# Two statistics blocks in other steps of the attention, and a signal of its own for the last expert's gate product

**Profile.** How to read it: one execution, slowest core, us unless ns; L and a number is a source line. 1 busy time by engine, 2 the same in 40 slices (tenths; PEclk the granted TensorE clock), 3 DMA queues, 4 the chain that set the end, 5 groups by cost and what they waited for, 6 DMA issues and landing times. The chain is left out here.

```text
span 1725.9 us, 25574 instructions
## 1 busy us (share of the span) xinstructions
PE 1630.6 (94%) x9280; PEld 1383.8 (80%) x9280; DVE 1212.9 (70%) x2669; ACT 736.3 (43%) x1447; POOL 543.0 (31%) x443
## 2 busy tenths in 40 slices
PE   7999989989999999999979999999989999999996
PEld 4688878878878888867867888888768788989895
DVE  6877677765445656646797999999867935666663
ACT  3333333434333334435426666666521324454442
POOL 2100020000000002332434666666400024777764
PEclk9999999999999999999999999999999999999998
DMA  6000000000010010031115222232141125666653
GB/s 226 4 1 1 1 1 1 1 25 25 0 50 1 1 13 13 19 107 55 33 50 204 66 77 77 79 90 79 58 160 50 49 64 151 147 152 158 140 120 37
DMA packets 80248, 111.55 MB, mean 65 GB/s; under 512 B 15982, under 2 KB 60154, under 8 KB 79868
## 3 DMA queue, kind: packets, MB, share of 16 engines
q1 hardware_dynamic: 66172, 91.43, 16.6%
q0 software_dynamic: 12288, 17.31, 5.6%
q10 hardware_dynamic: 1664, 1.18, 0.2%
HBM read 81.59 MB, written 27.68 MB: 63 GB/s over the span
## 5 line engine op out<-in xcount | busy, mean ns | idle before, releaser
L3037 POOL DMA_INDIRECT out<-k_eo,idx x64 | 117.2, 1832 | 75.4 <-DVE k_eo L3129 60.7
L1926 POOL DMA_INDIRECT k_xe<-rows_dram,idx x64 | 82.5, 1288 | 179.0 <-DVE idx L2970 140.7
L1759 PE MATMUL d_pO<-d_sp,d_raw 128*128 128x257 f32 x512 | 114.6, 380 | 3.4 <-DVE x L1211 3.3
L1759 PEld LDWEIGHTS d_pO<-d_sp,d_raw 128*128 128x128 f32 x512 | 95.7, 189 | 17.8 <-DVE x L1211 4.1
L537 ACT ACTIVATE b_p<-b_pS,b_nmax 128x2048 f32<-128x2048 f32 (+14 forms) x32 | 40.6, 1270 | 142.0 <-DVE b_nmax L678 142.0
L61 PE MATMUL b_pO<-b_vh,b_ph 128*128 128x256 f32 x302 | 87.9, 291 | 4.7 <-DVE b_pl L660 4.6
L62 PE MATMUL b_pO<-b_vh,b_pl 128*128 128x256 f32 x302 | 85.5, 283 | 0.0
L63 PE MATMUL b_pO<-b_vl,b_ph 128*128 128x256 f32 x302 | 85.4, 283 | 0.0
L333 POOL TENSOR_TENSOR x<-x,b_vrow 128x256 f32<-128x256 f32 x32 | 24.0, 782 | 190.8 <-DVE b_hs L606 190.7
L2119 ACT ACTIVATE g_dlm<-d_cumb,mod 128x128 f32<-128x128 f32 x256 | 78.5, 395 | 2.9 <-DMA d_cumb<-cum_dram 2.9
L3088 ACT ACTIVATE k_act_g<-k_pg 128x512 f32<-128x512 f32 x64 | 38.3, 599 | 88.6 <-PE k_pu L63 88.6
(11 more groups left out here) (565 smaller groups left out, 5345.7 us busy)
## 6 DMA issues: line engine op xcount, KB each, us to landing
d_cumb<-cum_dram SPq DMA_DIRECT2D x32, 512.0 KB, 4.3
k_wf<-in_WgT SPq DMA_DIRECT2D x16, 512.0 KB, 3.9
k_wf<-in_WuT SPq DMA_DIRECT2D x16, 512.0 KB, 4.9
k_wf<-in_WdT SPq DMA_DIRECT2D x16, 512.0 KB, 7.0
rows_dram<-h_hx SPq DMA_DIRECT2D x32, 136.0 KB, 3.9
x<-in_x SPq DMA_DIRECT2D x8, 512.0 KB, 9.6
d_w<-in_w SPq DMA_DIRECT2D x4, 1024.0 KB, 6.2
uT_dram<-d_ug SPq DMA_DIRECT2D x16, 256.0 KB, 2.4
```

The source lines that it names most:

```text
L1759: last = nc.tensor.matmul(pO[:, t % 2, 0:PW], raw[e][:, t * P:(t + 1) * P], proc[e], start=e == 0, stop=e == E - 1)
L1926: nc.gpsimd.indirect_dma_start(out=m.xe[:, e % 2, t, :], out_offset=None, in_=m.rows, in_offset=bass.IndirectOffsetOnAxis(ap=column(m, e, ...
L3037: nc.gpsimd.indirect_dma_start(out=out, out_offset=bass.IndirectOffsetOnAxis(ap=column(m, e, t), axis=0), in_=eo[:, e % 2, t, :], in_offse ...
```

**Starting point.**

- median of three runs: 1725.29 us
- profiled execution's own time: 1727.6 us
- its span: 1725.9 us
- TensorE matmul busy: 1630.6 us (94%)
- VectorE busy: 1212.9 us (70%)
- ScalarE busy: 736.3 us (43%)
- GpSimd busy: 543.0 us (31%)

**Task.**

```python
h = _layernorm(x, axis=-1) * (1 + ca) + sa
x = x + ga * _L0_attn_ref(h, ...)     # keep = j >= i - 16; softmax; att @ v
h = _layernorm(x, axis=-1) * (1 + cb) + sb
x = x + gb * _L0_ffn_ref(h, ...)
h = _layernorm(x, axis=-1) * (1 + ca) + sa
x = x + ga * _L1_attn_ref(h, ...)     # 256-long Mamba2
h = _layernorm(x, axis=-1) * (1 + cb) + sb
x = x + gb * _L1_ffn_ref(h, ...)
# of the last: 16 experts, each on the tokens that it picks
h = jax.nn.gelu(g, approximate=False) * u        # g = x_tok @ Wg, u = x_tok @ Wu
eo = jnp.einsum('becf,edf->becd', h, Wd) * topk_w[..., None]
flat = flat.at[flat_idx].add(eo.reshape(-1, d))
```

**Change tried.** Statistics of group 6 go from step 12 to step 13, those of group 7 from step 13 to step 16. The layer statistics of half the rows go from step 19 to step 20. In the last expert's last feature block the gate product signals by itself, ScalarE's gelu waits for that signal alone, and VectorE takes the low part of the block before ahead of the last product.

```diff
-        stats_at = [-1, -1, 1, 4, 8, 10, 12, 13]
+        stats_at = [-1, -1, 1, 4, 8, 10, 13, 16]
         centred_at = [-1, -1, 2, 6, 11, 14, 18, 22]
         scaled_at = [-1, -1, 3, 7, 12, 15, 19, 23]
         key_part_at = [-1, 2, 5, 9, 14, 17, 21, 25]
-        SQUARES_AT, HALF_AT, TURN_AT = 9, 19, 27
+        SQUARES_AT, HALF_AT, TURN_AT = 9, 20, 27
...
                     n = (i * 2 + k) * FT + f
-                    act.wait_ge(s["gu_ready"], n + 1)
+                    final = last and f == FT - 1
+                    if final:
+                        act.wait_ge(s["gate_ready"], 1)
+                    else:
+                        act.wait_ge(s["gu_ready"], n + 1)
...
+                    final = last and f == FT - 1
+                    if final:
+                        hidden_low(i, k, f - 1)
+                        dve.wait_ge(s["gu_ready"], n + 1)
                     dve.wait_ge(s["gelu_done"], n + 1)
...
-                    if f:
+                    if f and not final:
                         hidden_low(i, k, f - 1)
...
+                        if last_one and f == FT - 1 and j == 0:
+                            last.then_inc(s["gate_ready"], 1)
                     last.then_inc(s["gu_ready"], 1)
...
-                     "part_ready part_done").split()
+                     "part_ready part_done gate_ready").split()
```

**Estimate beforehand.** TensorE was taken to bound the attention, except where a late low part on VectorE holds a ring slot. The terms summed as 11 - 3.5 + 1 = 8.5 us less, from 1725.3 to about 1717 us, range 1711.5 to 1722.5.

**Outcome.** The kernel needs nearly the same time, 0.44% less.

The kernel after takes 1717.74 us (median of 8 runs, 1716.23 to 1722.05), the kernel before 1725.39 us (8 runs, 1721.97 to 1728.44). The ratio is 0.9956, with a 95% interval from 0.9945 to 0.9968: 7.6 us less, between 5.5 and 9.5. The change is a gain, near the 1717 us that were forecast, but two terms of the forecast sum were far off.

A forecast was written before the change was run, and what follows sets the result against it.

The forecast's parts named there:

- The waits: TensorE's key waits in steps 12 and 19 end with ScalarE's high part, saving 2.9 and 2.5 us.
- The half clock: After the waits in steps 12 and 19, shorter idle leaves the clock up, saving 2.8 us twice.
- The cost of the new steps: TensorE stands 1.7 to 2.8 us for step 16's statistics block, some 1.5 us after step 20; 3.5 us taken back.
- The end: Last expert: earlier gelu starts the down product 1.5 us sooner; part may be lost to scatter landings, so 1 us counted.
- The way to a slower kernel: New stands in steps 17 and 21 drop the clock, 3 us each, old places stay half: about 1728 us; slower 0.03.

**Why the forecast time was right and two of its terms were not.**

**The main cause.** In two places of the attention VectorE put a block of small statistics between scaling a group and taking the low part of its transposed keys, which is what frees a product's PSUM slot, and TensorE, whose three PSUM slots were then full, stood idle for it. Moved away, the two waits fell from 3.35 to 0.53 us and from 2.92 to 0.79 us: 5.0 us. With the idle time TensorE's clock had also fallen to 1.2 GHz just as its longest products began; that is gone as well, and is worth about 3.0 us on the average of four executions for each wait. With the group statistics alone in new steps the kernel took 3.6 us less, with half's statistics alone 4.0 us less, with the end alone 1.9 us less (not clear of zero); with all three 7.6 us less.

**The waits: right but for 0.4 us.** 5.4 us were forecast, 5.0 found. The forecast had both new waits end with ScalarE's high part. In step 12 that is so: VectorE is idle for 0.38 us and starts the low part when the high part is there. In step 19 it is not: the first high part is written at 237.41, but VectorE is in an operation of 0.8 us until 237.79 and starts the low part with its end, so 0.79 us of wait are left.

**The half clock: right in mechanism, wrong in size.** The sum took 2.8 us for each wait, from the one trace of the kernel before, in which the granted clock stood at 0.50 (1.2 GHz) for 6.8 us at both. The price is read as the time from the start of the transposes that end a wait to the last maximum of the next row. At full clock (the kernel after, and the kernel before with the waits filled) it is 6.91 and 6.92 us in step 13 and 3.06 and 3.07 us in step 20. With the waits (3.35 us in step 12 each time, 2.92 to 3.10 us in step 19) it was, in four executions each:

| | half clock at the wait, us | us to the last maximum | loss, us |
|---|---|---|---|
| step 13, kernel before, first trace | 6.8 | 9.45 | 2.5 |
| step 13, kernel before, second trace | 3.4 | 8.39 | 1.5 |
| step 13, end alone changed | 3.4 | 8.39 | 1.5 |
| step 13, half's statistics alone moved | 3.4 | 8.37 | 1.5 |
| step 20, kernel before, first trace | 6.8 | 5.45 | 2.4 |
| step 20, kernel before, second trace | 0 | 3.05 | 0.0 |
| step 20, end alone changed | 3.4 | 4.45 | 1.4 |
| step 20, group statistics alone moved | 3.4 | 4.46 | 1.4 |

The means are 1.7 and 1.3 us, 3.0 together, not 5.6. The first trace was the dearest of the executions at both places. That the clock cost time at all is shown by filling the waits of the kernel before with products that nothing uses: TensorE goes on no earlier than before, the clock stands at 1.00, and the kernel took 2.1 us less (0.2 to 4.1).

The Trainium skill, on the page "TensorE: Matmul & The Clock Gate" (section "HAM oscillation — how this bites in real kernels"), puts the penalty of a slowed array at half of the slowed time. The traces come near that where TensorE works all through it: 3.4 us at half cost 1.4 to 1.5 us after these waits and 1.7 us near 750 us; of the 6.8 us in step 13 the first one was still wait, so they cost 2.5. The same page of the Trainium skill says, in "What's actually happening", that one kernel has different numbers of matmuls at the low clock in different runs; the kernel before, with 6.8 and 3.4 us at half clock after the one wait and 6.8 and 0 us after the other in its two traces, agrees.

**The cost of the new steps: wrong, 3.5 us forecast, about 0.5 found.** The sum held that VectorE has 0.50 us to spare in step 17 and that TensorE stands for the rest of the statistics block. It took VectorE's own idle time for the whole slack. But with three slots the first query's slot is needed again only by the third product behind it, the second value product; TensorE runs the second query and the first value product, 1.4 us each, before it must wait. In the kernel before, VectorE was done with the first query's low part at 223.12 and that product began at 224.21: another 1.1 us of slack. So the block of 2.2 us met 0.5 + 1.1 us of slack. The wait that was left shows as 0.20 us, and the row of step 17 lost 0.5 us against that of step 13 (5.9 us earlier became 5.3 us). After step 20 nothing was lost: against the first trace of the kernel before, VectorE's last maximum ahead of half's statistics comes 9.87 us earlier and its first query part behind them 9.85 us, also because half's statistics took less time there (below).

**The end: right, 1 us forecast.** The forecast took 1.5 us for the earlier gelu and left a part for the last scatters' wait for the landing of those before. In the traces the down product starts 1.4 us earlier against the product before it, the last scatters 1.3 us. The discount had a ground: the first of them is now released by the landing of the scatter before, not by VectorE. With the end alone changed the time does not show it clear of zero.

**The way to a slower kernel did not come.** The forecast saw one if new stands in steps 17 and 21 dropped the clock there while the old places kept their half clock. The new stand in step 17 is 0.2 us, and the granted clock is 1.00 from 160 to 262 us in both traces of the kernel after, though scaling still leaves idle time of 0.7 us (step 12) and 1.4 us (step 19).

Found terms: 5.0 + 3.0 - 0.5 + 1.4 = 8.9 us, inside the measured 5.5 to 9.5. Two errors, a clock price 2.6 us too high and a cost 3.0 us too high, nearly cancelled. That was luck, and it is why the forecast of 8.5 us was so close.

**What stays open.** A term can be missing. Five of the eight traces have 3.4 us at half clock near 750 us, and in each of them VectorE's lead over the first trace of the kernel before falls by 1.7 us there. They are all three without half clock at the two waits (the kernel after twice, the filled waits) and two of the five with it. Whether the change brings this stretch on is argued from these few traces and not shown. If every execution of the kernel after had it and a third of those before, it would take back 1.1 us, an estimate, and 7.8 of the 8.9 us would be left.

The executions of the table were also not all on one chip: the partly changed kernels ran on one, the second trace of the kernel before on another. How much of the difference in half clock belongs to the chip was not separated. On one chip it varies too: in the 35 executions of the kernel before the mean granted clock goes from 0.983, with about 1730 us, to 0.990, with about 1723 us.

Runs of one kernel spread over 6 to 8 us. In the traces that goes with half clock in later stages, where the change edits nothing: the two executions of the kernel after had 6.8 and 20.4 us of it between 1230 and 1265 us, and differ by 4.3 us in span. Why it is so long in some executions was not tested.

**What to carry to other kernels.**

Look at what an off-path engine does between producing a tile and freeing the slot for the next: side work belongs in the steps without that hand-over, even where the step looks busier. Price the clock that such a wait brings down from several executions, since one trace can show twice the usual half clock, or none. And count a slot ring exactly: with three slots the wait hits the third job after, not the second, which here turned 3.5 us of feared cost into 0.5.

**What the runs showed of the hardware that was not expected.**

Waits alike to a hundredth of a microsecond had different stretches at 1.2 GHz behind them: 6.8 or 3.4 us with 3.35 us of wait, 6.8 us or none with 2.92 us. Filled with unused products, the first wait ended as before, the second 0.2 us later, and the clock stayed at 1.00.

Half's statistics took 2.25 us in step 19 and 0.86 us in step 20 (first start to the start of the operation after it). Two of its seven operations, by the timeline before:

```profile
242.34 0.56 DVE L85 TENSOR_TENSOR mean<-st 128x16 f32<-128x16 f32 x1
...
242.92 0.71 DVE L87 TENSOR_TENSOR rstd<-st 128x16 f32<-128x16 f32 x1
```

and after:

```profile
244.62 0.17 DVE L85 TENSOR_TENSOR mean<-st 128x16 f32<-128x16 f32 x1
...
244.81 0.18 DVE L87 TENSOR_TENSOR rstd<-st 128x16 f32<-128x16 f32 x1
```

GpSimd was at work for 2.02 of 2.50 us there before and for 0.05 of 1.20 us after. In step 12 and step 19 five of VectorE's small operations took 0.56 to 0.71 us, and each of them ended 0.02 to 0.04 us after one of GpSimd's additions did. The group statistics likewise took 3.30 us in step 12 and 2.21 us in step 16, where GpSimd stood still. The Trainium skill, "SBUF — State Buffer", section "SBUF: two separate sides", has VectorE and GpSimd share a pair of ports that one of them holds for a whole instruction; operations of 0.17 us that become 0.56 to 0.71 us beside GpSimd's additions, and end as these end, agree with it; no run here took GpSimd's work away alone. The old steps were thus doubly dear: the scaling that ends just ahead of the statistics is also what releases GpSimd.
